# The last stage of a graph and tropical network: a gate by tanh, and three accumulating DMAs

**Profile.** One profiled execution on the slowest core, in us unless ns is written; L12 is line 12 of the kernel. 1 busy time (PEld: TensorE's weight loads), 2 busy tenths in 40 slices (PEclk: granted clock), 3 DMA queues, 4 the chain that ended last, 5 costly groups with the idle time before them and its releaser, 6 DMA issues. The chain is left out here.

```text
span 14726.2 us, 234843 instructions
## 1 busy us (share of the span) xinstructions
PE 10602.6 (72%) x53340; PEld 3996.6 (27%) x53340; DVE 13932.6 (95%) x12807; ACT 13560.6 (92%) x15112; POOL 11216.3 (76%) x4808
## 2 busy tenths in 40 slices
PE   8995566666666666666666666666666666999998
PEld 5664111111111111111111111111111112454454
DVE  6775899999999999999999999999999998999998
ACT  3444899999999999999999999999999998999998
POOL 2333999999999999999999999999999990000000
PEclk9996899999999999999999999999999999999999
DMA  2116788888888888888888888888788885333332
GB/s 58 46 44 221 255 276 271 272 275 272 274 271 277 271 275 272 271 275 279 275 273 270 275 273 272 275 271 277 270 273 275 273 274 173 79 83 80 84 78 71
DMA packets 1077229, 3287.93 MB, mean 223 GB/s; under 512 B 118296, under 2 KB 344352, under 8 KB 1074086
## 3 DMA queue, kind: packets, MB, share of 16 engines
q1 hardware_dynamic: 987180, 2784.16, 57.3%
q0 software_dynamic: 89216, 493.12, 10.1%
HBM read 3045.97 MB, written 163.79 MB: 218 GB/s over the span
## 5 line engine op out<-in xcount | busy, mean ns | idle before, releaser
L1051 ACT ACTIVATE t_achain<-t_achain 128x976 f32<-128x976 f32 x12240 | 10737.4, 1252 | 168.1 <-PE t_achain L999 167.1
L1084 DVE SCALAR_TENSOR_TENSOR t_vchain<-t_row,cut,t_vchain 128x992 f32<-128x992 f32 x9144 | 10681.8, 1251 | 102.9 <-PE t_vchain L999 56.9
L999 PE MATMUL t_achain<-t_ax,t_awt 64*128 64x464 bf16 (+1 forms) x24576 | 4786.4, 380 | 3580.0 <-ACT t_achain L1051 3137.7
L967 POOL TENSOR_TENSOR t_grun<-t_grun,t_grow 128x1600 f32<-128x1600 f32 x2040 | 7264.4, 3561 | 6.7
L999 PE MATMUL t_vchain<-t_vx,t_vwt 64*128 64x480 bf16 (+1 forms) x18432 | 3626.5, 376 | 98.1 <-DVE t_vchain L1084 63.6
L999 PEld LDWEIGHTS t_achain<-t_ax,t_awt 64*128 64x128 bf16 x24576 | 1183.2, 93 | 7890.2 <-ACT t_achain L1051 7724.3
L970 POOL TENSOR_SCALAR t_grun<-t_grun,wt 128x1600 f32<-128x1600 f32 x2040 | 3233.8, 1585 | 0.1
L1255 POOL DMA_DIRECT2D f_cl<-f_cvx x128 | 109.6, 857 | 2185.4 <-DVE f_cvx L1454 2165.3
L999 PEld LDWEIGHTS t_vchain<-t_vx,t_vwt 64*128 64x128 bf16 x18432 | 910.8, 93 | 1036.6 <-DVE t_vchain L1084 986.6
L1390 ACT ACTIVATE f_piece<-f_t,f_rel,coef 128x1024 f32<-128x1024 f32 x768 | 920.2, 1231 | 0.2 <-DVE f_ccv L1505 0.2
L1287 PE MATMUL f_chain<-f_t,f_diag 128*128 128x512 f32 x1536 | 790.2, 640 | 176.3 <-ACT f_chain L1403 170.2
(11 more groups left out here) (129 smaller groups left out, 6758.4 us busy)
## 6 DMA issues: line engine op xcount, KB each, us to landing
t_row<-dx_scratch SPq DMA_DIRECT2D x4608, 496.0 KB, 5.8
t_grow<-dx_scratch POOLq DMA_DIRECT2D x256, 1600.0 KB, 10.8
f_t<-t_scratch SPq DMA_DIRECT2D x128, 512.0 KB, 3.6
f_cl<-f_cvx POOLq DMA_DIRECT2D x128, 512.0 KB, 4.4
t_scratch<-t_vout SPq DMA_DIRECT2D x74, 496.0 KB, 5.0
t_vx<-dxs_scratch SPq DMA_DIRECT2D x591, 48.0 KB
t_vx<-dxs_scratch SPq DMA_DIRECT2D x591, 45.0 KB
dxs_scratch<-n_part SPq DMA_DIRECT2D x96, 256.0 KB, 3.9
```

Source lines behind the costliest of these rows:

```text
L967: pool.tensor_tensor(grun[:, f], old, src, ALU.add).then_inc(g_moved, 1)
L999: mm = pe.matmul(chain[:, lo:hi], weights[p0:p0 + HALF], x[p0:p0 + HALF, 0:hi - lo], start=first, stop=True, skip_group_check=True)
L1051: act.activation(achain[g][:, 0:AW], achain[g][:, 0:AW], ACT.Relu).then_inc(a_relued, 1)
L1084: ins = dve.scalar_tensor_tensor(chain, row[:, r], cut, chain, ALU.max, ALU.max)
```

**Starting point.**

| what | value |
|---|---|
| median of three executions | 14729.18 us |
| the profiled execution, its span | 14728.3 us, 14726.2 us |
| first gate of the last stage | at 12391.53 us |
| 13200 to 13400 us, of 200: PE, DVE, ACT, POOL busy | 189.50, 191.32, 192.73, 10.28 us |
| granted PE clock there | 0.97 |
| adding DMA, 512 KB, from issue to landing | 4.4 us |
| starts of DVE's first operation in one block | 13547.38, 13564.57, 13584.33, 13601.61, 13618.89, 13635.93, 13653.21, 13670.49 us (f = 0 to 7) |

**Task.**

```python
t = jnp.max(xx[:, None, :] + Wt[None, :, :], axis=-1) + bt
z = t[:, :, None]
cvx = jnp.max(z * sl_cvx[None] + of_cvx[None], axis=-1)    # 8 lines
ccv = jnp.min(z * sl_ccv[None] + of_ccv[None], axis=-1)    # 8 lines
trop = s * cvx + (1.0 - s) * ccv                           # s = sigmoid(alpha)
classical = jax.nn.gelu(xf @ Wc + bc, approximate=False)
g = jax.nn.sigmoid(xf @ Wg + bg)
fused = g * trop + (1.0 - g) * classical
out = fused @ Wd + bd                                      # then x + out
```

**Modification.** The gate becomes tanh(z/2) and the sigmoid is put together on DVE: with halved lines and half the gelu taken off, (gate + 1) times the difference is the same product. `end_sum` is gone: a DMA issued by POOL adds `ccv`, now double buffered, to `cvx` after a step's last minimum. `end_sub` and `end_mul` move to places 7 and 10 of 13 in DVE's order; they were at 4 and 6 of 14. The offsets that were subtracted ahead of time are added inside two operations that become scalar_tensor_tensor. The output's bias was a small product on PE for each tile of 128 tokens; it is now added to the residual `x1` by a third DMA, once a block. The output product goes over steps 1 to 6 with 11 tiles' products each (9 in the last), where there were 12.

```diff
-    ORDER = ("x_pair", "end_sum", "c_pair", "end_sub", "c_pair2", "end_mul", "c_merge2",
-             "x_6", "c_4", "x_chain", "c_5", "x_7", "c_6", "c_7")
+    ORDER = ("x_pair", "c_pair", "c_pair2", "c_merge2", "x_6", "c_4", "end_sub", "x_chain", "c_5", "end_mul",
+             "x_7", "c_6", "c_7")
...
-    DOWN = TT * (FT + 1) // DOWN_SLOTS
+    DOWN = -(-TT * FT // DOWN_SLOTS)
...
+                def add_bias(i):
+                    pool.wait_ge(ld_x1, i * 16 + 16)
+                    pool.dma_start(x1[:], s.bd[:].unsqueeze(1).to_broadcast([P, TT, D]), accum_op=ALU.add)\
+                        .then_inc(bias_in, 16)
+                for i in range(NI):
                     for f in range(FT):
...
+                        if i > 0 or f > 0:
+                            add_last(i - (f == 0), (f - 1) % FT)
+                        pool.wait_ge(alu_done, done(i, f, "c_7"))
+                        pool.dma_start(cvx[:, f % 2], ccv[:, f % 2], accum_op=ALU.add).then_inc(summed[f % 2], 16)
+                        if f == 1 and i > 0:
+                            add_bias(i - 1)
...
-                        if f < 0:
-                            mm = pe.matmul(ps_o[:, q % 2, k % OT], s.ident[:], s.bd[:], start=True, stop=False)
...
-                    act.activation(gate[:, f % GR], ps_h[:, slot], ACT.Sigmoid, bias=s.bg[:, f:f + 1])\
+                    act.activation(gate[:, f % GR], ps_h[:, slot], ACT.Tanh, bias=s.bg[:, f:f + 1], scale=0.5)\
...
-                        dve.scalar_tensor_tensor(x, x, base[:, f:f + 1], ccv[:], ALU.add, ALU.add)\
...
+                        dve.wait_ge(summed[f % 2], h * (2 * ADDS) + par * ADDS + f // 2 * 16 + 16)
                         dve.wait_ge(h_read, gelu_read(i, f))
-                        dve.tensor_tensor(x, x, g, ALU.subtract).then_inc(alu_done, 1)
+                        dve.scalar_tensor_tensor(x, g, -0.5, x, ALU.mult, ALU.add).then_inc(alu_done, 1)
...
-                        dve.tensor_tensor(x, x, gate[:, f % GR], ALU.mult).then_inc(alu_done, 1)
+                        dve.scalar_tensor_tensor(x, gate[:, f % GR], 1.0, x, ALU.add, ALU.mult).then_inc(alu_done, 1)
...
-                        dve.tensor_tensor(x, x, take(3), ALU.max).then_inc(alu_done, 1)
+                        dve.scalar_tensor_tensor(xs, xs, offset(0, X0), take(3), ALU.add, ALU.max).then_inc(alu_done, 1)
...
-                        dve.tensor_tensor(ccv[:], ccv[:], take(4), ALU.min).then_inc(alu_done, 1)
+                        dve.scalar_tensor_tensor(cs, cs, offset(1, C0), take(4), ALU.add, ALU.min).then_inc(alu_done, 1)
```

More of the change, by code:

```diff
@@ L220, in _ @@
                     for f in range(FT):
-                        dve.tensor_scalar(s.coef[:, n, f], s.coef[:, n, f], sig[:, n // 2, f:f + 1], None,
-                                          ALU.mult).then_inc(coef_done, 1)
+                        dve.tensor_scalar(s.coef[:, n, f], s.coef[:, n, f], sig[:, n // 2, f:f + 1], 0.5,
+                                          ALU.mult, ALU.mult).then_inc(coef_done, 1)
+                dve.tensor_scalar(s.bg[:], s.bg[:], 0.5, None, ALU.mult).then_inc(coef_done, 1)
 def stage_gnn(s):
@@ L1118, in stage_ffn @@
     C0, C1 = 1, 3
-    ORDER = ("x_pair", "end_sum", "c_pair", "end_sub", "c_pair2", "end_mul", "c_merge2",
-             "x_6", "c_4", "x_chain", "c_5", "x_7", "c_6", "c_7")
+    ORDER = ("x_pair", "c_pair", "c_pair2", "c_merge2", "x_6", "c_4", "end_sub", "x_chain", "c_5", "end_mul",
+             "x_7", "c_6", "c_7")
     DV = len(ORDER)
-    ENDS = 3
+    ENDS = 2
     POS = {name: k + 1 for k, name in enumerate(ORDER)}
@@ L1133, in stage_ffn @@
     DOWN_SLOTS = FT - 2
-    DOWN = TT * (FT + 1) // DOWN_SLOTS
-    TAKE = {-(-(q + 1) * OT * (FT + 1) // DOWN): q for q in range(OQ)}
-    assert (NP, FT % GR, FT % TR, X0 + 3, DOWN * DOWN_SLOTS) == (8, 0, 0, NP, TT * (FT + 1))
+    DOWN = -(-TT * FT // DOWN_SLOTS)
+    TAKE = {-(-(q + 1) * OT * FT // DOWN): q for q in range(OQ)}
+    assert (NP, FT % GR, FT % TR, X0 + 3) == (8, 0, 0, NP)
     with ExitStack() as ctx:
@@ L1149, in stage_ffn @@
         dif = sb("f_dif", [P, 4, FT, NP - 1])
-        rel = sb("f_rel", [P, 2, FT, NP])
-        base = sb("f_base", [P, FT])
+        rel = sb("f_rel", [P, FT])
         diag = sb("f_diag", [P, FT, CHAIN, P])
@@ L1157, in stage_ffn @@
         gate = sb("f_gate", [P, GR, W])
-        cvx, ccv = sb("f_cvx", [P, 2, W]), sb("f_ccv", [P, W])
+        cvx, ccv = sb("f_cvx", [P, 2, W]), sb("f_ccv", [P, 2, W])
         piece = sb("f_piece", [P, AR, W])
@@ L1171, in stage_ffn @@
         added = [[sem(f"f_added{par}{k}") for k in range(2)] for par in range(2)]
+        summed = [sem(f"f_summed{k}") for k in range(2)]
         ADDS = FT // 2 * 16
+        bias_in = sem("f_bias_in")
         x1v = s.x1_d.rearrange("(n p) d -> p n d", p=P)
@@ L1240, in _ @@
             def _(pool):
-                pool.wait_ge(tables_done, 5)
+                pool.wait_ge(tables_done, 3)
                 for f in range(FT):
@@ L1245, in _, with add_last @@
                         pool.tensor_scalar(diag[:, f, m], s.ident[:], slope, None, ALU.mult).then_inc(diag_done, 1)
-                def step(i, h, par):
-                    for f in range(FT):
[L1249 to L1258, removed]
+                def add_last(i, f):
+                    if f < FT - 1:
+                        pool.wait_ge(alu_done, done(i, f + 1, "end_mul"))
+                    elif is_last(i):
+                        pool.wait_ge(alu_done, NI * FT * DV + ENDS)
+                    else:
+                        pool.wait_ge(alu_done, done(i + 1, 0, "end_mul"))
+                    pool.dma_start(cl[:, i % 2, f], cvx[:, f % 2], accum_op=ALU.add).then_inc(added[i % 2][f % 2], 16)
+                def add_bias(i):
[3 more added lines that the diff above has]
+                for i in range(NI):
+                    for f in range(FT):
+                        if i > 0 or f > 0:
[4 more added lines that the diff above has]
+                            add_bias(i - 1)
+                add_last(NI - 1, FT - 1)
+                add_bias(NI - 1)
             @block.tensor
@@ L1297, in down @@
                             pe.wait_ge(added[par][k], before * ADDS)
-                    for j in range(part * DOWN, (part + 1) * DOWN):
-                        k, f = j // (FT + 1), j % (FT + 1) - 1
+                    for j in range(part * DOWN, min((part + 1) * DOWN, TT * FT)):
+                        k, f = j // FT, j % FT
                         q = k // OT
-                        if k % OT == 0 and f < 0 and not (is0(i) and q < 2):
+                        if k % OT == 0 and f == 0 and not (is0(i) and q < 2):
                             pe.wait_ge(o_done, i * OQ + (q - 1))
-                        if f < 0:
-                            mm = pe.matmul(ps_o[:, q % 2, k % OT], s.ident[:], s.bd[:], start=True, stop=False)
-                        else:
-                            mm = pe.matmul(ps_o[:, q % 2, k % OT], cl[:, par, f, k * P:(k + 1) * P], wd[:, f],
-                                           start=False, stop=(f == FT - 1))
+                        mm = pe.matmul(ps_o[:, q % 2, k % OT], cl[:, par, f, k * P:(k + 1) * P], wd[:, f],
+                                       start=(f == 0), stop=(f == FT - 1))
                         if k % OT == OT - 1 and f == FT - 1:
@@ L1389, in line @@
                             room(k)
-                            act.activation(piece[:, k % AR], ti, ACT.Identity, bias=rel[:, side, f, p:p + 1],
+                            act.activation(piece[:, k % AR], ti, ACT.Identity, bias=s.coef[:, 2 * side + 1, f, p:p + 1],
                                            scale=s.coef[:, 2 * side, f, p:p + 1]).then_inc(piece_done, 1)
@@ L1417, in step @@
                         line(8, 1, 7)
-                act.wait_ge(tables_done, 5)
+                act.wait_ge(tables_done, 3)
                 for k in range(2):
@@ L1434, in _, with end @@
                     .then_inc(tables_done, 1)
[L1435 to L1442, removed]
+                dve.tensor_tensor(rel[:], coef[:, 3, :, C1], coef[:, 3, :, C0], ALU.subtract).then_inc(tables_done, 1)
+                dve.wait_ge(tables_done, 3)
+                def end(i, f, h, par, k):
                     x, g = cvx[:, f % 2], cl[:, par, f]
-                    dve.wait_ge(alu_done, at)
                     if k == 0:
-                        dve.scalar_tensor_tensor(x, x, base[:, f:f + 1], ccv[:], ALU.add, ALU.add)\
-                            .then_inc(alu_done, 1)
-                    elif k == 1:
+                        dve.wait_ge(summed[f % 2], h * (2 * ADDS) + par * ADDS + f // 2 * 16 + 16)
                         dve.wait_ge(h_read, gelu_read(i, f))
-                        dve.tensor_tensor(x, x, g, ALU.subtract).then_inc(alu_done, 1)
+                        dve.scalar_tensor_tensor(x, g, -0.5, x, ALU.mult, ALU.add).then_inc(alu_done, 1)
                     else:
```

(38 more changed lines are left out.)

**Forecast.** PE, ACT and DVE were taken to bind the last stage together; savings meet a new wait on the adding DMA. Steps sum to 142 us a block, as before, so no change: 14730 us, within 14660 to 14805.

**After the run.** Change in run time: +0.14%.

The changed kernel takes 14745.03 us (median of 20 executions, 14734.28 to 14752.56), the kernel before 14725.66 us (20 executions): a ratio of 1.0014, with a 95% interval of 1.0007 to 1.002, or 19.4 us more. The profiled execution has a span of 14744.6 us, 18.4 us above the one of before.

What follows compares the result with a forecast made beforehand.

Steps and rivals of the forecast that it cites:

- three savings: Last stage, each step: ACT loses 1.28 us of table loads, PE about 0.4 us of bias products, DVE one 1.19 us operation.
- a new wait: DVE's next first operation waits for the adding DMA triggered by end_mul: 6.0 us pass where DVE alone needs 4.8.
- the sum: Last stage, one block of eight steps: 3 x 16.9 + 3 x 18.0 + 17.9 + 19.4 = 142 us, as before.
- The table loads go if tanh shares the gelu's table: ACT, between gates and gelus: with one shared function table, loads of 1.28 us a step disappear.
- 6.0 us from the start of end_mul to the next first operation: DVE at a step's end: end_mul 1.28 us, hand-over 0.3 us and DMA landing 4.4 us, together 6.0 us.
- The strongest way to slower: Adding DMAs and loads share engines: each landing 0.6 us later in all 128 steps, giving 14805 us; chance of slower 0.31.
- 16.9 us for odd steps, 18.0 us for even ones: Odd: 6.0 us plus nine DVE operations, 10.9 us. Even: second gate waits for end_mul, delaying ACT's work before c_pair2.
- strongest way to faster: ACT runs far enough ahead that even steps also take 16.9 us, giving about 14660 us; chance of faster 0.33.
- 17.9 us for step 7 and 19.4 us for step 0: Steps where PE lacks output products and falls to a lower clock stay some 1 to 1.5 us longer.
- PE's 0.4 us a step: PE loses the output's bias products, about 0.4 us of each step with output products.
- The tail: The kernel's end gains 3 us on PE and loses about 5 us to the new DMA.

**Why the prediction was right, and where its terms were off.**

**The main cause.** The change takes work from three engines, and it moves `end_mul` from place 6 of 14 to place 10 of 13 in DVE's order. Two things depend on `end_mul` and now wait for it: the adding DMA, which must land before DVE's next first operation may reuse the buffer, and on ACT the second gate of each even step. Of the kernel's own parts, the tanh and the bias DMA alone make it 87.6 us faster; the joining DMA, which adds `ccv` to `cvx`, costs 107 us with the order that it forces, and what is left is the measured 19.4 us. That the waits make up this cost is shown by two edits of the changed kernel that leave the number and size of its transfers as they are: a third `cvx` buffer, which takes away nearly all of the wait for the adding DMA, gains 44 us, the second gate made one step later 100 us, and both together 150 us. With both the kernel takes 14594.55 us, 43 us further below the kernel before than with the tanh and the bias DMA alone: without the waits, the joining DMA in place of an operation of DVE seems to pay; whether the two edits would help without that DMA too was not tried.

Traffic has a share in the waits. In step 5 of each block the adding DMA landed 1.5 us late, behind a load of 1 MB, which is some 24 us over 16 blocks. That is an estimate, 1.5 us times 16. Both edits took the effect away too, so neither the 44 nor the 100 us are the price of one wait alone. Moving the gate also took away PE's slow first link of step 7 and shortened that of step 1; how much of the 100 us lies in these links no run shows.

**No change, 14730 us, within 14660 to 14805.** It came to 14745 us. The statement that three savings would be cancelled by a new wait was right. That the sum came so close is in part luck: single steps were off by up to 2.4 us either way (step 0 was put 2.0 us too high, steps 1, 5 and 7 2.4, 1.9 and 1.6 us too low, the even steps 2, 4 and 6 about 1 us too high), and the block came out only 1.4 us too low. Nor did the chances favour this outcome much, with 0.33 for faster, 0.36 for the same and 0.31 for slower.

**The table loads go if tanh shares the gelu's table.** They went: none is left between the gates and the gelus, 1.28 us a step, and with the tanh as the only change the kernel took 52.6 us less. The Trainium skill ("ScalarE: Activation LUTs", section "Table sets: the hidden batching unit") lists tanh beside exp and sigmoid and not beside gelu. No load stood between tanh and gelu in this trace, so here one set held both, and the trace decides.

**6.0 us from the start of end_mul to the next first operation.** Measured: 6.03 to 6.20 us in six of eight steps, so hand-over and landing (0.3 + 4.4 us) were right. In step 5 it was 7.53 and in step 7 6.76 us. In step 5 a load of 1 MB had been issued 1.8 us ahead of the adding DMA, and the landing took 6.0 us; why step 7 is late stays open. The strongest way to slower, each landing 0.6 us later in all 128 steps, thus came true in part: by 1.5 us in step 5 and 0.8 us in step 7, and by 0.4 us on the mean of the eight steps (6.37 us).

**16.9 us for odd steps, 18.0 us for even ones.** The even steps were put higher because their second gate waits for `end_mul` and delays the pieces that ACT makes for `c_pair2`, DVE's third operation. The mechanism was right, its place and size were not. The late gate delays the step behind an even one: measured from first operation to first operation the even steps 2, 4 and 6 took 16.9 to 17.1 us, and the odd step 3, where nothing else disturbed, 17.5 us. The wait before `c_pair2` was 0.45 us there and not the 1.1 us of the sum. With the second gate moved away, steps 1 to 6 took 16.8 to 17.0 us, which is the 16.9 us of the sum for all of them, and the time was 14643 us; the prediction's strongest way to faster had put that at 14660 us.

**Steps around the ones without output products, 17.9 us for step 7 and 19.4 us for step 0.** Steps 7, 0 and 1 took 19.46, 17.43 and 19.32 us. The prediction had the lower clock of PE in steps 7 and 0, and the chain (three links that PE makes for each step) behind the late gate; but its sum had no time for PE idling before a late chain and making its first link slowly in steps 7 and 1. Before the change PE idled 4.5 us before the first link of step 0 and of step 1, and these links took 3.7 to 3.8 us instead of 1.9. After it PE idled 2.8, 3.7 and 5.2 us before those of steps 7, 0 and 1, and they took 3.3, 3.5 and 3.7 us on the mean: a slow link more in each block, and the delay falls into the odd steps again. Taken in pairs of an even and an odd step the sum held: 36.3, 34.9, 34.9 and 35.9 us were put down for steps 0 and 1, 2 and 3, 4 and 5, 6 and 7, and 36.8, 34.6, 35.7 and 36.3 us came. The pair most under-sized, 4 and 5, is the one with the late landing. The block was put at 142 us and took 143.4, against 141.6 before; that is the whole of the 19.4 us and a little more, given back at both ends of the stage.

**PE's 0.4 us a step.** The prediction took the bias products off PE but gave this no time of its own. What it is worth behind the two waits no run shows; with the tanh in place and without the joining DMA it was worth 35 us, most of it in steps 3 and 6, which PE then held (18.36 and 17.69 us, and 17.25 us each without the products).

**The tail.** It was reckoned 2 us longer and was 2.1 us shorter, from the last step's first operation on: the two last operations now wait for the joining DMA (3.4 us more between the last minimum and the end of end_mul), but the last step is about 1 us shorter and the output products and their sums end about 4 us sooner.

**What to carry to other kernels.**

When an operation that frees a buffer or triggers a transfer moves later in an engine's order, count the time from it to the next operation that needs the buffer, and lay it beside the transfer's own hand-over: three operations of 1.1 to 1.2 us don't cover 0.3 + 4.4 us. Then look for everything else that waits on the same operation; here a gate on another engine cost more than the DMA's hand-over did (100 us gained by moving the gate, 44 us by the third buffer), and moving it in ACT's order took no buffer and no work. Work saved on three balanced engines showed here only when they no longer waited for one shared operation.

**What the runs showed of the hardware.**

The clock of PE: in the changed kernel from 13552.9 to 13556.5 us, after 4.12 us of idling, the granted clock was 0.50 (1.2 GHz) and four link products took 3.78 us; from 13500 to 13534 us, with PE nearly always busy, it was 1.00 (2.4 GHz) and four took 1.88 us.

A scalar_tensor_tensor with constants in place of its scalar took 1219 ns, as the tensor_tensor it replaced, and one with a scalar per partition 1279 ns, at the same size. So of the four operations that became scalar_tensor_tensor two did not grow, `end_sub` and `end_mul`, though the prediction's 6.0 us had `end_mul` at 1.28 us; the other two, which add an offset per partition, went from 1219 and 1220 ns to 1279 and 1280 ns.

Two adding DMAs of 512 KB between the same kinds of buffers landed after 4.4 us (to `cl`) and 6.5 us (`ccv` to `cvx`), by the medians. The slower one is issued within 0.2 us of a load of 512 KB, as both follow a step's last operation; that this is the reason was not tried. The bias, 1 MB, kept POOL 1.9 us and landed after 11.2 us.
